# A token tower on one core: other arithmetic for the gate, the thresholds and two norms, and a new order of the work

## The chip, the core and the metric

The kernel runs on one NeuronCore of a Trainium2 chip, in one launch. The metric is the device time of the execution in microseconds (us). Five engines take part, each with its own instruction queue that it works off in order: TensorE (PE, matrix products into the eight banks of PSUM), VectorE (DVE), ScalarE (ACT), GpSimd (POOL) and SyncE (SP, which starts DMA transfers). POOL also starts the indirect transfers (scatters by row index). Engines meet through semaphores only.

## The reference

There are 16 sequences of 128 tokens with 128 features. Cut to what matters:

```python
# token block
x = emb[ids] + pos;  x = norm(x) * g1 + b1
a, g = split(conv3(x) + conv_b)                   # causal, 3 taps, 128 -> 256
h = norm(a * sigmoid(g) + x) * g2 + b2            # first norm of the loop below (0)
# spiking attention, on norm(h): second norm (1)
s_q, s_k = (norm(h) @ Wq.T >= 0.25), (norm(h) @ Wk.T >= 0.25);  s_v = (norm(h) @ Wv.T >= 0.3)
h = h + ((causal(s_q @ s_k.T)) > 0.1) @ s_v
# mixture of experts on xf = norm(h): third norm (2); top 2 of 16
h = h + xf + sum_e weight_e * (gelu(xf @ W1[e] + b1[e]) @ W2[e] + b2[e])
```

The divisor of the second norm never has to be applied: `norm(h) @ Wq.T >= 0.25` is the same as `centred(h) @ Wq.T >= 0.25 * sqrt(var + eps)`, row by row, and the kernel compares so.

## The kernel before, in words

The program has three parts.

**Front.** The 16 sequences are worked in four groups (g = 0 to 3) of four, each a 128 x 512 tile (features or tokens in the partitions). Every group passes the same steps, and each engine holds its own share of them:

- PE: `x0` (lookup by one-hot product, L876 and L877), `conva` and `convg` (the two halves of the convolution, three fp32 products each, L884), `zc` (removes the mean of u + x, L902 and L903: two products per sequence, one for u and one for x, added in PSUM), `turnb` (turns back, L914), `h0c` (removes the mean of h, L919), `qk` (L932, L933), `thr` (adds minus the threshold of each row to both, L938, L939), `v` (L944), `score` (L951), `attn` (L960), `h1c` (L919), `logits` (L975), `rank` (L983 to L991).
- ACT: `tanh` and `a` (the gate as tanh and half of the other half, L475 and L480), `sq1`, `sq2`, `sq3` (mean squares of the three norms: four ACTIVATEs per group, each with an accumulator read, L488), `h0` (L495), `xf` (L502), `copy` (L508). ACT holds one set of function tables at a time and loads another when a function needs it (ACT_TABLE_LOAD).
- DVE: `onehot`, `x1` (L611, L613), `glu` (L620), `zhat` (L629), `diag` (L635), `spikeqk` (L641, L643), `spikev` (L649), `mask` (L657), `h1` (L664), `choose` (top two experts, L677 to L696), `slot` (the row of each token in its expert's region, L701 to L706).
- POOL: `rs1`, `rs2`, `rs3` (eps and the power of each norm's mean squares, L405 and L406), and four scatter steps per group, `scatter0` to `scatter3`, of two indirect DMAs each (L414): 32 in all, which write the tokens' rows to their experts' regions in DRAM. A scatter waits for the group's `slot` and `copy`.

**The order** in each queue is fixed when the program is written: the table `STAGES` (L238 on) gives every step of every group a planned start, `front` (L257) sorts the steps that an engine has by it, and the engine's instructions are written in that order. The numbers in the table do nothing else. Semaphores make a step wait for its inputs and for the bank of PSUM that it writes; everything behind it in its queue waits too.

**Routing.** After the last `slot`, DVE makes the expert counts and the table of 48 tiles (L714 to L738), PE turns h1 back, ACT and SP start eight zero fills each, ACT takes two exponentials (L520, L521) and touches gelu once (L522), DVE makes the top-two weights (L759 to L766), and PE runs 24 products that serve nothing but its clock (L1019). SP starts the first load of a tile's rows (L337) only when all 32 scatters have landed.

**Experts.** 48 tiles of 128 rows: turn (L1031), two products (L1044, L1054), gelu (L536), the second bias (L785), one scatter by POOL per tile (L428). DVE copies each tile's W1 beforehand (L780). At the end the two parts of each token are added and stored.

Of the kernel before, what the change touches and what calls it, by code (L numbers as in the profile page):

```python
# [19 lines left out]
ALU = mybir.AluOpType  # L20
# [3 lines left out]
P = 128  # L24
# [10 lines left out]
def tower_kernel(nc, x, emb, pos, g1, b1, conv_w, conv_b, g2, b2, Wq, Wk, Wv, Wr, br, W1, fb1, W2, fb2, out):  # L35
# [26 lines left out]
    with ExitStack() as ctx:  # L62
# [3 lines left out]
        def sem(name):  # L66
# [13 lines left out]
        cols_half = sb("cols_half", [P, 2])  # L80
# [7 lines left out]
        minus_th = sb("minus_th", [P, P])  # L88
# [110 lines left out]
        cols_half_ready = sem("cols_half_ready")  # L199
# [31 lines left out]
        def by_seq(ap, n=P):  # L231
# [6 lines left out]
        STAGES = dict(onehot=(9.2, 9.9, 10.7, 13.0), x0=(10.1, 17.2, 24.2, 31.5), x1=(11.4, 18.4, 25.3, 33.5),  # L238
                      convg=(14.6, 21.6, 28.9, 37.1), conva=(13.2, 20.2, 27.5, 35.4),
                      tanh=(16.2, 23.2, 30.5, 38.7), a=(14.8, 21.8, 29.1, 37.7), glu=(17.2, 24.2, 32.7, 39.9),  # L240
                      zc=(18.2, 25.1, 33.9, 43.3), sq1=(19.4, 26.3, 35.1, 47.1), rs1=(20.9, 27.8, 36.6, 48.9),
                      zhat=(22.7, 29.6, 38.4, 52.5), turnb=(23.6, 32.5, 41.9, 54.7), h0=(24.3, 33.2, 42.6, 55.4),
                      h0c=(26.1, 34.9, 44.3, 56.4), qk=(26.6, 40.6, 52.5, 63.2), sq2=(27.6, 36.4, 45.8, 57.1),
                      rs2=(29.4, 38.2, 47.3, 60.5), diag=(32.0, 41.4, 51.8, 62.5), thr=(33.0, 42.4, 53.8, 64.2),
                      v=(30.3, 38.8, 47.3, 58.6), spikeqk=(35.1, 43.5, 54.9, 65.3),
                      spikev=(31.2, 40.6, 49.3, 64.2), score=(36.8, 45.2, 56.9, 67.0),
                      mask=(37.3, 48.6, 57.4, 67.5), attn=(38.5, 49.5, 58.4, 68.4), h1=(39.1, 51.0, 61.8, 68.9),
# [36 lines left out]
        def flat(ap):  # L284
            return ap.rearrange("p o n -> p (o n)")

        work = dict(pos=work_c, tanh=work_c, a=work_d, u=work_a, zhat=work_b, diag=work_d)

        def zero_fill(eng, e):

# [792 lines left out]
```

## Time and profile before

| | |
|---|---|
| time of the kernel before | 222.5 us, median of 3 runs (221.88 to 222.59) |
| the profiled execution | 224.36 us, its span (first to last instruction) 222.6 us, mean granted clock 0.832 |
| busy: PE, DVE, ACT, POOL | 165.8 us (74%), 84.8 us (38%), 77.9 us (35%), 103.0 us (46%) |
| chain that ended last, by engine | PE 63%, POOL 10%, issue 9%, DVE 8%, DMA 6%, ACT 2% |
| convolution, L884 | 24.4 us in 48 products |
| scatters of the front, L414 | 32.6 us in 32 instructions, 10.6 us of idle time before them |
| scatters of the experts, L428 | 47.3 us in 48 instructions |
| ACT_TABLE_LOAD | three, at L444, L475 and L522, 1.283 us each |

A line such as L414 is a line of the kernel's text. "Granted clock" is the TensorE clock that the chip let through in a stretch, as a share of 2.4 GHz: 1.00 is 2.4 GHz and 0.50 is 1.2 GHz. Matmul records overlap in a timeline; the chain of waits shows the same work end to end. A 128 x 128 fp32 product stands as two records, and so does a 128 x 512 one.

### The profile page before, as it was taken

The numbers are of one execution on the slowest core, as the hardware profiler recorded it, in microseconds if no ns is written. First come the engines' busy times: TensorE is split into PE (matmuls) and PEld (weight loads), VectorE is DVE, ScalarE is ACT, GpSimd is POOL, SyncE is SP. The second block draws the span as 40 slices with busy tenths as digits, with TensorE's granted clock in tenths as the row PEclk, the third lists the DMA queues.
The fourth block names the chain that finished last, engine by engine and source line by source line (L and its number), as shares of the span: only waits on it lengthen the run. The fifth ranks groups of instructions, "written<-read, shape, count | busy, mean of one in ns | idle before, by whom it ended". The sixth has DMA issues, their size and how long they took to land.

```text
span 222.6 us, 3532 instructions
## 1 busy us (share of the span) xinstructions
PE 165.8 (74%) x888; PEld 116.3 (52%) x888; DVE 84.8 (38%) x270; ACT 77.9 (35%) x299; POOL 103.0 (46%) x138
## 2 busy tenths in 40 slices
PE   5967689999999968868649900999999999960000
PEld 3423346484566655554536300887787799950000
DVE  2173021221616363284679520134344423220085
ACT  2100412322233442153330300365665578740150
POOL 7000002004031246767777771077777777777070
PEclk9996955969999995999555875599999999996555
DMA  3499700000000001101114511234344432100496
GB/s 69 99 347 295 273 3 0 0 0 1 0 0 3 0 1 35 39 15 36 49 36 146 161 50 49 59 104 116 101 111 123 113 107 64 30 17 12 139 240 188
DMA packets 23779, 18.00 MB, mean 81 GB/s; under 512 B 4093, under 2 KB 21571, under 8 KB 23632
## 3 DMA queue, kind: packets, MB, share of 16 engines
q1 hardware_dynamic: 20048, 12.96, 21.5%
q0 software_dynamic: 2560, 4.27, 5.8%
q10 hardware_dynamic: 1152, 0.54, 0.9%
q8 instruction: 8, 0.13, 0.3%
q14 instruction: 11, 0.09, 0.1%
HBM read 11.30 MB, written 7.51 MB: 84 GB/s over the span
## 4 chain that ended last, share of the span: by engine, by line
PE 63%; POOL 10%; issue 9%; DVE 8%; DMA 6%; ACT 2%; SPq 1%; DVEq 0%; POOLq 0%
PE bank L1054 12%; PE bank L884 11%; PE bank L1044 10%; POOL slots L414 6%; PE bank L919 5%; POOL parts L428 3%; PE bank L902 3%; PE bank L1031 3%; PE bank L876 2%; PE bank L903 2%; DMA work_a<-parts 2%; PE bank L877 2%; PE bank L932 2%; PE bank L933 2%; DVE work_c L802 2%
## 5 line engine op out<-in xcount | busy, mean ns | idle before, releaser
L428 POOL DMA_INDIRECT parts<-work_a,xt x48 | 47.3, 985 | 24.3 <-DVE work_a L785 17.3
L414 POOL DMA_INDIRECT slots<-stage,slot_of x32 | 32.6, 1019 | 10.6 <-issue 8.7
L536 ACT ACTIVATE act_hT<-bank,tile_b 128x128 f32<-128x128 f32 x96 | 30.1, 364 | 20.1 <-PE bank L1044 20.1
L405 POOL TENSOR_SCALAR meansq_e<-meansq 128x4 f32<-128x4 f32 x12 | 2.8, 233 | 70.6 <-ACT squares L488 70.6
L1054 PE MATMUL bank<-w_sb,act_hT 128*128 (+1 forms) x192 | 32.5, 292 | 1.4 <-issue 0.3
L1054 PEld LDWEIGHTS bank<-w_sb,act_hT 128*128 128x128 f32 x192 | 25.5, 193 | 7.6 <-issue 7.2
L785 DVE TENSOR_TENSOR work_a<-bank,fb_bc 128x128 f32<-128x128 f32 x48 | 14.0, 292 | 36.7 <-PE bank L1054 36.7
L884 PE MATMUL bank<-x1T,convw_sb 128*128 128x512 f32 x48 | 24.4, 658 | 1.2 <-DVE x1T L613 1.2
L488 ACT ACTIVATE squares<-bank 128x128 bf16<-128x128 f32 x48 | 12.6, 285 | 29.6 <-PE bank L903 15.3
L1031 PE MATMUL bank<-ident,xt 128*128 128x128 f32 x48 | 13.8, 288 | 11.3 <-DMA xt<-slots 11.3
L1044 PE MATMUL bank<-xtT,tile_w 128*128 128x128 f32 x128 | 21.1, 291 | 0.3 <-issue 0.3
L1044 PEld LDWEIGHTS bank<-xtT,tile_w 128*128 128x128 f32 x128 | 18.1, 205 | 0.7 <-issue 0.7
L526 ACT ACTIVATE xtT<-bank 128x128 f32<-128x128 f32 x48 | 13.3, 278 | 11.9 <-PE bank L1031 11.9
L884 PEld LDWEIGHTS bank<-x1T,convw_sb 128*128 128x128 f32 x48 | 10.0, 216 | 12.7 <-issue 12.7
L780 DVE COPY tile_w<-w_sb 128x256 f32 x32 | 10.4, 325 | 12.2 <-PE bank L1044 9.9
L1031 PEld LDWEIGHTS bank<-ident,xt 128*128 128x128 f32 x48 | 7.2, 150 | 12.1 <-DMA xt<-slots 12.1
L488 ACT ACTIVATION_READ_ACCUMULATOR squares<-bank 128x1 f32 x48 | 10.3, 215 | 0.0
L1044 PE MATMUL bank<-xtT,w_sb 128*128 128x128 f32 x64 | 9.8, 275 | 0.0
L876 PE MATMUL bank<-onehot,emb_g 16*128 16x512 f32 x8 | 5.4, 756 | 4.8 <-issue 3.1
L919 PE MATMUL bank<-centre,h1T 128*128 128x128 f32 x32 | 6.5, 364 | 3.2 <-DVE h1T L664 3.2
L406 POOL TENSOR_TENSOR scale_of<-meansq_e,minus_half 128x4 f32<-128x4 f32 x8 | 8.3, 1041 | 0.7
L902 PEld LDWEIGHTS bank<-centre,work_a 128*128 128x128 f32 x32 | 6.8, 258 | 3.2 <-issue 3.2
(184 smaller groups left out, 256.6 us busy)
## 6 DMA issues: line engine op xcount, KB each, us to landing
xt<-slots SPq DMA_DIRECT2D x48, 66.0 KB, 1.9
w_sb<-in_L_ffn_W_dram SPq DMA_DIRECT2D x1, 2048.0 KB, 9.9
fb_bc<-in_L_ffn_b_dram SPq DMA_DIRECT2D x1, 1024.0 KB, 6.2
work_b<-parts SPq DMA_DIRECT2D x4, 256.0 KB, 3.7
work_a<-parts SPq DMA_DIRECT2D x4, 256.0 KB, 5.3
out_dram<-work_c SPq DMA_DIRECT2D x4, 256.0 KB, 2.4
parts<-work_a,xt POOLq DMA_INDIRECT x48, 2.3
slots<-zero_rows SPq DMA_DIRECT2D x9, 66.0 KB, 6.0
```

Of the source, the lines that this page charges most:

```text
L414: pool.indirect_dma_start(out=slots, out_offset=bass.IndirectOffsetOnAxis(ap=slot_of[:, g, k, s:s + 1].bitcast(U32), axis=0), in_=stage[:, ...
L428: pool.indirect_dma_start(out=parts, out_offset=bass.IndirectOffsetOnAxis(ap=xt[:, u, ROW_PLACE:ROW_PLACE + 1].bitcast(U32), axis=0), in_= ...
L488: last = act.activation(blocks(squares[:, which, g, :], s), blocks(src, s), ACT.Square, scale=P ** -0.5, accum_out=meansq[:, which, g, s:s ...
L526: act.activation(xtT[:, j % HB, :], bank[j % XB][:, 0:P], ACT.Copy).then_inc(t_xT, 1)
L536: last = act.activation(act_hT[:, b, c, :], bank[2 + b][:, c * P:(c + 1) * P], ACT.Gelu, bias=tile_b1[:, c, j:j + 1])
L785: dve.tensor_tensor(y_sb[:, u, :], bank[5 + b][:, 0:D], flat(fb2_bc[:, expert_of(j), :]), ALU.add).then_inc(t_y, 1)
L884: last = pe.matmul(by_seq(bank[3 - half][:]), convw_sb[:, w, half * D:(half + 1) * D], x1T[:, g, :, w:w + L], start=(w == 0), stop=(w == T ...
L902: pe.matmul(blocks(bank[4], s), blocks(work["u"][:, g, :], s), centre[:], start=True, stop=False)
L919: last = pe.matmul(blocks(dst, s), blocks(rows[:, g, :], s), centre[:], start=True, stop=True)
L1031: pe.transpose(bank[j % XB][:, 0:P], xt[:, u, 0:D], ident[:]).then_inc(t_xT_psum, 1)
L1044: last = pe.matmul(bank[2 + b][:, c * P:(c + 1) * P], w1[:, c * P:(c + 1) * P], xtT[:, b, :], start=True, stop=True)
L1054: last = pe.matmul(bank[5 + j % 2][:, 0:D], act_hT[:, b, c, :], flat(w2_sb[:, expert_of(j), c, :]), start=(c == 0), stop=(c == 1))
```

## The change

Four pieces of arithmetic and the order of the front are changed; routing and experts have the same text.

- **Sigmoid gate.** ACT makes sigmoid(g + bias) in one ACTIVATE (`gate`). `a` is gone: `glu` on DVE reads the other half straight from PSUM, adds its bias and multiplies by the gate. The halved biases (`cols_half`) go away.
- **Sum on DVE.** `glu` has a second DVE instruction, z = u + x. `zc` has one product per sequence instead of two.
- **One threshold product.** `thr` makes the row thresholds once, in bank 0; ACT copies them out (`th`), and `spikeqk` compares Q and K with that tile in two tensor-by-tensor instructions. `v`, which writes the same bank, now waits for `th`.
- **Third norm.** `sq3a` is one ACTIVATE of 128 x 512 on ACT, and `sq3` one reduction of 128 x 512 on DVE.
- **Order.** All planned starts are new. Each queue's steps, sorted by them (step.group):

```text
POOL before: rs1.0 rs1.1 rs2.0 rs1.2 rs2.1 rs3.0 rs2.2 rs1.3 s0.0 s1.0 rs3.1 s2.0 rs2.3 s3.0 s0.1 rs3.2 s1.1 s2.1 rs3.3
             s3.1 s0.2 s1.2 s2.2 s3.2 s0.3 s1.3 s2.3 s3.3          (s = scatter)
POOL after:  rs1.0 rs2.0 rs1.1 rs2.1 rs1.2 rs3.0 s1.0 rs2.2 s0.0 rs1.3 rs3.1 s2.0 s3.0 s0.1 rs2.3 rs3.2 s3.1 s1.1 s2.1
             s2.2 s0.2 rs3.3 s1.2 s3.2 s2.3 s0.3 s1.3 s3.3
PE after:    weights x0.0 weightsc convg.0 conva.0 zc.0 x0.1 convg.1 turnb.0 conva.1 h0c.0 qk.0 zc.1 x0.2 thr.0 convg.2 v.0
             conva.2 turnb.1 score.0 h0c.1 attn.0 zc.2 x0.3 h1c.0 logits.0 qk.1 thr.1 convg.3 v.1 conva.3 turnb.2 rank.0
             score.1 h0c.2 zc.3 attn.1 qk.2 h1c.1 thr.2 logits.1 v.2 score.2 turnb.3 h0c.3 rank.1 attn.2 h1c.2 qk.3 logits.2
             thr.3 v.3 rank.2 score.3 attn.3 h1c.3 logits.3 rank.3
PE before:   x0.0 weights conva.0 convg.0 weightsc x0.1 zc.0 conva.1 convg.1 turnb.0 x0.2 zc.1 h0c.0 qk.0 conva.2 convg.2
             v.0 x0.3 turnb.1 thr.0 zc.2 h0c.1 conva.3 score.0 convg.3 attn.0 v.1 h1c.0 qk.1 logits.0 turnb.2 thr.1 zc.3
             h0c.2 score.1 v.2 rank.0 attn.1 h1c.1 qk.2 logits.1 thr.2 turnb.3 h0c.3 score.2 attn.2 v.3 rank.1 h1c.2 ...
DVE after:   onehot.0-3 x1.0 glu.0 x1.1 zhat.0 glu.1 diag.0 x1.2 zhat.1 spikeqk.0 spikev.0 glu.2 mask.0 h1.0 x1.3 diag.1
             sq3.0 zhat.2 choose.0 spikeqk.1 spikev.1 glu.3 slot.0 mask.1 h1.1 diag.2 sq3.1 spikeqk.2 zhat.3 spikev.2
             choose.1 mask.2 slot.1 h1.2 sq3.2 diag.3 choose.2 spikeqk.3 slot.2 mask.3 spikev.3 h1.3 sq3.3 choose.3 slot.3
ACT after:   weights weightsc gate.0 sq1.0 gate.1 h0.0 sq2.0 sq1.1 th.0 gate.2 h0.1 sq2.1 sq1.2 sq3a.0 th.1 xf.0 copy.0
             gate.3 h0.2 sq2.2 sq1.3 sq3a.1 th.2 xf.1 h0.3 copy.1 sq2.3 sq3a.2 xf.2 th.3 copy.2 sq3a.3 xf.3 copy.3
```

The core of the diff:

```diff
-                      rs2=(29.4, 38.2, 47.3, 60.5), diag=(32.0, 41.4, 51.8, 62.5), thr=(33.0, 42.4, 53.8, 64.2),
+                      sq2=(38.4, 54.7, 72.1, 85.9), rs2=(40.6, 56.9, 74.4, 90.6), qk=(38.2, 59.6, 74.5, 89.9),
...
-            act.activation(cols_half[:], cols[:, CA.start:CG.stop], ACT.Copy, scale=0.5).then_inc(cols_half_ready, 1)
-            act.wait_ge(cols_half_ready, 1)
...
-            def gate_tanh(g):
+            def gate(g):
                 act.wait_ge(convg_psum, g + 1)
-                act.activation(work["tanh"][:, g, :], bank[2][:], ACT.Tanh, scale=0.5,
-                               bias=cols_half[:, 1:2]).then_inc(tanh_ready, 1)
-            def gate_a(g):
-                act.wait_ge(conva_psum, g + 1)
-                act.activation(work["a"][:, g, :], bank[3][:], ACT.Identity, scale=0.5,
-                               bias=cols_half[:, 0:1]).then_inc(a_ready, 1)
+                act.activation(work["gate"][:, g, :], bank[2][:], ACT.Sigmoid, bias=cols[:, CG]).then_inc(gate_ready, 1)
...
+            def squares_of(which, full, src):
+                def run(g):
+                    act.wait_ge(full, g + 1)
+                    act.activation(work["squares"][:, g, :], src[:], ACT.Square, scale=P ** -0.5).then_inc(sq_ready[which], 1)
+                return run
...
+            def evacuate_thresholds(g):
+                act.wait_ge(th_psum, g + 1)
+                act.activation(work["threshold"][:, g, :], bank[0][:], ACT.Copy).then_inc(th_ready, 1)
...
             def glu(g):
-                dve.wait_ge(tanh_ready, g + 1)
-                dve.wait_ge(a_ready, g + 1)
-                dve.scalar_tensor_tensor(out=work["u"][:, g, :], in0=work["tanh"][:, g, :], scalar=1.0,
-                                         in1=work["a"][:, g, :], op0=ALU.add, op1=ALU.mult).then_inc(u_ready, 1)
+                dve.wait_ge(gate_ready, g + 1)
+                dve.wait_ge(conva_psum, g + 1)
+                dve.scalar_tensor_tensor(out=work["u"][:, g, :], in0=bank[3][:], scalar=cols[:, CA],
+                                         in1=work["gate"][:, g, :], op0=ALU.add, op1=ALU.mult).then_inc(u_ready, 1)
+                dve.wait_ge(u_ready, g + 1)
+                dve.tensor_tensor(by_seq(work["z"][:, g, :]), by_seq(work["u"][:, g, :]), x1T[:, g, :, PAD:],
+                                  ALU.add).then_inc(z_ready, 1)
...
-                dve.wait_ge(qk_psum, 2 * g + 1)
-                dve.tensor_scalar(spike_q[:, g, :], bank[5][:], 0.0, None, ALU.is_ge)
+                dve.wait_ge(th_ready, g + 1)
                 dve.wait_ge(qk_psum, 2 * g + 2)
-                dve.tensor_scalar(spike_k[:, g, :], bank[6][:], 0.0, None, ALU.is_ge).then_inc(spikes_ready, 1)
+                dve.tensor_tensor(spike_q[:, g, :], bank[5][:], work["threshold"][:, g, :], ALU.is_ge)
+                dve.tensor_tensor(spike_k[:, g, :], bank[6][:], work["threshold"][:, g, :],
+                                  ALU.is_ge).then_inc(spikes_ready, 1)
...
+            def sum_squares(which):
+                def run(g):
+                    dve.wait_ge(sq_ready[which], g + 1)
+                    dve.tensor_reduce(meansq[:, which, g, :], by_seq(work["squares"][:, g, :]), AX_X,
+                                      ALU.add).then_inc(ms_ready[which], 1)
+                return run
...
             def centre_z(g):
-                pe.wait_ge(u_ready, g + 1)
+                pe.wait_ge(z_ready, g + 1)
...
-                    pe.matmul(blocks(bank[4], s), blocks(work["u"][:, g, :], s), centre[:], start=True, stop=False)
-                    last = pe.matmul(blocks(bank[4], s), x1T[:, g, s, PAD:], centre[:], start=False, stop=True)
-                last.then_inc(zc_psum, 1)
+                centre_rows(bank[4], work["z"], g).then_inc(zc_psum, 1)
...
                 pe.wait_ge(diag_ready, g + 1)
-                pe.matmul(bank[5][:], minus_th[:], work["diag"][:, g, :], start=False, stop=True).then_inc(qk_psum, 1)
-                pe.matmul(bank[6][:], minus_th[:], work["diag"][:, g, :], start=False, stop=True).then_inc(qk_psum, 1)
+                pe.matmul(bank[0][:], th_all[:], work["diag"][:, g, :], start=True, stop=True).then_inc(th_psum, 1)
             def project_v(g):
-                pe.wait_ge(ms_ready[1], g + 1)
+                pe.wait_ge(th_ready, g + 1)
```

## Rows read from the trace of the kernel before

**Rows 1.** The chain that ended last: start us, us, what.
```profile
108.82 1.15 ACT squares L488 x8
...
132.63 0.96 POOL slots L414
```

**Rows 2.** Timeline of POOL: start us, us, engine line operation, [idle before <-releaser].
```profile
84.47 1.36 POOL L414 DMA_INDIRECT slots<-stage,slot_of  x1 [1.12 <-DVE slot_of L706]
...
96.06 0.23 POOL L405 TENSOR_SCALAR meansq_e<-meansq 128x4 f32<-128x4 f32 x1 [2.48 <-ACT squares L488]
...
110.06 0.23 POOL L405 TENSOR_SCALAR meansq_e<-meansq 128x4 f32<-128x4 f32 x1 [0.32 <-ACT squares L488]
110.37 1.04 POOL L406 TENSOR_TENSOR scale_of<-meansq_e,minus_half 128x4 f32<-128x4 f32 x1
...
133.90 0.96 POOL L414 DMA_INDIRECT slots<-stage,slot_of  x1 [0.30 <-issue]
```

**Rows 3.** Timeline of DVE: the first and last group's slot numbers.
```profile
83.36 0.17 DVE L706 CAST slot_of<-slot_f 128x8 int32<-128x8 f32 x1
...
115.52 0.22 DVE L706 CAST slot_of<-slot_f 128x8 int32<-128x8 f32 x1
```

**Rows 4.** TensorE in stretches: us, busy (instructions), PEclk (granted clock), DMA share, GB/s.
```profile
28.20:38.30 10.10, 9.66 (x23) 0.50 0.01 2
...
45.30:48.70 3.40, 3.40 (x17) 0.50 0.00 0
48.70:83.40 34.70, 32.67 (x171) 0.99 0.00 1
```

**Rows 5.** Timeline of PE: first group's convolutions, second group's lookup.
```profile
18.22 6.94 PE L884 MATMUL bank<-x1T,convw_sb 128*128 128x512 f32 x12 [1.18 <-DVE x1T L613]
...
28.64 2.04 PE L876 MATMUL bank<-onehot,emb_g 16*128 16x512 f32 x2 [2.70 <-issue]
```

**Rows 6.** Timeline of ACT: the loads of function tables, a copy out, the exponentials.
```profile
26.56 1.28 ACT L475 ACT_TABLE_LOAD   x1
...
60.04 0.78 ACT L495 ACTIVATE h0T<-bank,cols 128x512 f32<-128x512 f32 x1 [2.70 <-PE bank L914]
...
125.53 0.42 ACT L520 ACTIVATE exps<-shifted 128x256 f32<-128x256 f32 x1 [12.29 <-issue]
...
126.09 1.28 ACT L522 ACT_TABLE_LOAD   x1
```

**Rows 7.** The chain again: steps of PE at the high clock.
```profile
43.30 1.09 PE bank L876 x2
...
64.40 2.58 PE bank L884 x6
...
70.06 0.95 PE bank L944 x8
...
72.00 0.86 PE bank L932 x2
...
74.52 0.48 PE bank L914 x4
```

**Rows 8.** Groups by line, 10 to 115 us: busy us, mean ns.
```profile
L620 DVE SCALAR_TENSOR_TENSOR work_a<-work_c,work_d 128x512 f32<-128x512 f32 x4 | 2.8, 688 | 13.5 <-ACT work_c L475 13.5
```

**Rows 9.** Timeline of DVE: choosing experts (first, last), a reduction, an expert's weights copied.
```profile
77.36 0.21 DVE L677 TENSOR_TENSOR raw_logits<-bank,scale_of 128x64 f32<-128x64 f32 x1
...
79.77 0.17 DVE L696 TENSOR_TENSOR chosen_sum<-group_sum,chosen_sum 128x16 bf16<-128x16 f32 x1
...
118.48 0.68 DVE L728 TENSOR_REDUCE tile_expert<-done_before 128x32 f32<-128x512 f32 x1
...
128.95 0.29 DVE L780 COPY tile_w<-w_sb 128x256 f32 x1 [0.92 <-issue]
```

**Rows 10.** Timeline of PE: warming products, first expert tile.
```profile
120.70 6.85 PE L1019 MATMUL bank<-ones_b,ident_b 128*128 128x512 bf16 x24
...
140.04 1.20 PE L1044 MATMUL bank<-xtT,tile_w 128*128 128x128 f32 x4 [0.27 <-issue]
```

More of the change, by code:

```diff
@@ L232, in by_seq @@
             return ap.rearrange("p (s n) -> p s n", n=n)
[L238 to L243, printed above, removed]
-                      rs2=(29.4, 38.2, 47.3, 60.5), diag=(32.0, 41.4, 51.8, 62.5), thr=(33.0, 42.4, 53.8, 64.2),
-                      v=(30.3, 38.8, 47.3, 58.6), spikeqk=(35.1, 43.5, 54.9, 65.3),
-                      spikev=(31.2, 40.6, 49.3, 64.2), score=(36.8, 45.2, 56.9, 67.0),
-                      mask=(37.3, 48.6, 57.4, 67.5), attn=(38.5, 49.5, 58.4, 68.4), h1=(39.1, 51.0, 61.8, 68.9),
-                      h1c=(40.1, 52.0, 62.7, 70.9), logits=(41.5, 53.4, 65.1, 75.3),
-                      sq3=(40.8, 52.7, 63.4, 71.6), rs3=(42.3, 56.3, 67.2, 73.9),
-                      choose=(45.0, 58.1, 69.7, 75.9), xf=(44.1, 58.4, 69.0, 75.7),
-                      copy=(48.4, 60.1, 70.7, 77.4), rank=(48.8, 62.0, 73.5, 79.7),
-                      slot=(50.1, 63.2, 74.2, 80.4), scatter0=(51.2, 64.6, 78.0, 88.2),
-                      scatter1=(53.8, 68.8, 80.6, 90.8), scatter2=(57.9, 71.3, 83.1, 93.3),
-                      scatter3=(62.1, 75.5, 85.7, 95.9), weights=(12.5, 12.6, 12.7, 12.8),
-                      weightsc=(15.9, 15.91, 15.92, 15.93))
@@ L285, in flat @@
             return ap.rearrange("p o n -> p (o n)")
-        work = dict(pos=work_c, tanh=work_c, a=work_d, u=work_a, zhat=work_b, diag=work_d)
+        work = dict(pos=work_c, gate=work_c, u=work_a, z=work_d, zhat=work_b, diag=work_d, threshold=work_c, squares=work_a)
         def zero_fill(eng, e):
@@ L709, in _ @@
             front(onehot=find_rows, x1=make_x1, glu=glu, zhat=norm_z, diag=make_diag, spikeqk=spikes_qk,
-                  spikev=spikes_v, mask=route_mask, h1=make_h1, choose=choose, slot=slots_of)
+                  spikev=spikes_v, sq3=sum_squares(2), mask=route_mask, h1=make_h1, choose=choose, slot=slots_of)
             dve.wait_ge(count_psum, 1)
@@ L873, in lookup @@
                 else:
[L874 to L875 removed]
+                    pe.wait_ge(gate_ready, g)
+                    pe.wait_ge(u_ready, g)
                 pe.matmul(bank[2][:], emb_g[:], onehot[:, g, :], start=True, stop=True)
@@ L892, in conv_a, with centre_rows @@
                 conv(0, g, conva_psum)
+            def centre_rows(dst, rows, g):
+                for s in range(GS):
+                    last = pe.matmul(blocks(dst, s), blocks(rows[:, g, :], s), centre[:], start=True, stop=True)
+                return last
             def centre_z(g):
-                pe.wait_ge(u_ready, g + 1)
+                pe.wait_ge(z_ready, g + 1)
                 if g == 0:
@@ L915, in turn_back @@
                 last.then_inc(zT_psum, 1)
-            def centre_rows(dst, rows, g):
-                for s in range(GS):
-                    last = pe.matmul(blocks(dst, s), blocks(rows[:, g, :], s), centre[:], start=True, stop=True)
-                return last
             def centre_h0(g):
```

42 lines of the change are left out of this document (28 added, 14 removed).

## The prediction

> **What bounds the kernel now.** I read the chain that ended last first. Backwards from the end it is the expert tiles, then from 134.9 us back to 111 us nothing but POOL's scatters, and before that PE with short steps of ACT, POOL and DVE between; the last step of the front that is not a scatter is the third norm of group 3 [rows 1]. So the front has two bounds, one after the other: PE until about 110 us, then a queue of scatters. POOL's timeline says how this came about. The first scatter starts at 84.47 us, the last ends at 134.86: 50.39 us in which POOL waited for work only once for long (2.48 us) [rows 2]. POOL's queue, not PE, has the end of the front in its hands from 84.5 us on; PE decides when it may start. The DVE timeline gives that start: group 0's slot numbers are ready at 83.53 (83.36 + 0.17) [rows 3]. Then the clock of TensorE: from 28.2 to 38.3 and from 45.3 to 48.7 us the granted clock is 0.50, that is 1.2 GHz, with PE busy for 13.06 of the 13.5 us [rows 4]; ahead of the first stretch PE had idled for 2.70 us [rows 5], in which ACT loaded the table for tanh for 1.28 us [rows 6]. The second begins just after another lookup [rows 7]; from 48.7 to 83.4 us the clock is 0.99 [rows 4].
>
> Everything after the last scatter is unchanged in text, so the question is: when does group 0's `slot` come, and how long is POOL's queue from there?
>
> **POOL's queue.** Before, four power steps stand behind the first scatter (rs3.1, rs2.3, rs3.2, rs3.3); after the change six do (rs2.2 and rs1.3 come too). One is 1.35 us (110.06 to 111.41), and a scatter 1.26 with its gap (0.96 and 0.30), so 2.53 us for a step of two [rows 2]. The number of scatters and of changes between the kinds is the same. If POOL never waits, the queue is 50.39 + 2 x 1.35 - (2.48 - 0.32) = 50.9 us. The first scatter follows `slot` by 0.94 us (84.47 - 83.53).
>
> **When group 0's slot comes.** The first convolution starts when it did: `weights` moves ahead of x0.0, where PE waits for DVE anyway, and DVE's fourth one-hot ends just as x0.0 does. It ends at 25.16 us (18.22 + 6.94) [rows 5]. Sigmoid's table load now falls between the weight copies and the first gate; even done after convg.0 it ends before conva.0 does. From here I add PE's steps at the high clock in the new order. Prices from [rows 7]: lookup 1.09 + 0.86 = 1.95; half of the convolution 2.58; a step of four fp32 blocks (zc, h0c, v, h1c, logits) 0.95; a 512-wide product 0.86, so qk 1.72 and the single threshold 0.86; turnb 0.48, and attn no more than that. A 128 x 512 DVE instruction is 0.69 [rows 8].
>
> - glu.0 is now two dependent DVE instructions and PE has nothing else: 1.5 of waiting. zc.0 0.95, x0.1 1.95, then x1.1 on DVE, two instructions, again with nothing behind the lookup: 1.5. convg.1, turnb.0, conva.1: 5.64. h0c.0, qk.0, zc.1, x0.2: 5.57. x1.2: 1.5, in which thr.0 is hidden. Sum 18.6, to 43.8 us.
> - convg.2, v.0, conva.2, turnb.1: 6.59. h0.1 on ACT 0.78 [rows 6], score.0 hidden. h0c.1, attn.0, zc.2, x0.3: 4.3. h1c.0, logits.0, qk.1, thr.1: 4.5; x1.3 is hidden under these. convg.3, v.1, conva.3: 6.1. Sum 22.3, to 66.1 us.
> - glu.3 stands ahead of slot.0 on DVE: 1.4; slot.0, three small instructions, 0.9: 68.4 us.
>
> That is with the high clock throughout. The two waits of 1.5 us around a lookup look to me like those ahead of which the clock fell before, and I take the same two low stretches again: 13.06 us of PE work there would have been half as long, so 6.5 us. slot.0 at 74.9 us instead of 83.5. The bounds: 0, and all of the 35.6 us of PE work in this walk at 1.2 GHz, 35.6 us more.
>
> **The sum.** First scatter 75.8, last one's end 75.8 + 50.9 = 126.7 instead of 134.86: 8.2 us less.
>
> **Can the supply keep up?** Counted from slot.0 (t): rs3.1 ends at t + 10.6 (two steps of scatters, three power steps, gaps). choose.1 then takes 2.6 [rows 9], mask.2 0.69, slot.1 0.9, so t + 14.8; s0.1 is up at t + 16. h1.2, h1c.2, the square and the sum end at t + 18.5 (t + 20 at the low clock); rs2.3 and rs3.2 are through at t + 21.2, five more steps of scatters at t + 34.1. From rs3.2's end group 3 needs choose.2 2.6, spikeqk.3 1.4, slot.2 0.9, mask.3 0.69, spikev.3 0.69, attn.3, h1.3 0.69, h1c.3, square and sum 1.4: some 10 us, 14 with the low clock, so t + 31 to t + 35. rs3.3 is therefore at most about 1 us late; I take 0.
>
> **Edits that cost nothing, and their cover.** Two ACTIVATEs in place of tanh and `a`: the gate (bounds 0.6 to 0.78, the copy out of h0 has the latter [rows 6]) is done while conva runs. `th` adds the wait diag, thr, th, v: in groups 0 to 2 a half of the convolution or other groups' products stand between; in group 3 ACT's xf.2 stands ahead of th.3, and the loss falls under POOL's backlog. The comparison with a tile has two tensor inputs, one in PSUM, as h1 has: about 0.69, with 0.6 to 0.8 as bounds. The third norm goes from 1.15 us of ACT [rows 1] to about 0.69 on ACT and 0.68 on DVE, a reduction's row [rows 9]: 0.3 more delay, which counts only in group 3 and there under the backlog. Without the backlog these would cost up to 3 us.
>
> **After the scatters.** Less queue behind slot.3 means less cover for the routing. Before, the first tile's first product came 5.18 us after POOL's end (140.04 against 134.86 [rows 2, 10]), and the first W1 copy ended 13.5 us after slot.3 (129.24 against 115.74 [rows 3, 9]). After rs3.3 six steps remain: 15.5 us, so the first product is 20.7 us behind rs3.3's end; slot.3 is 4.3 behind it as before, the copy at 17.8, or 19.1 with one more table load. For there is one more: the trace has no load ahead of the exponentials, only one for gelu right behind them [rows 6]. The Trainium skill (ScalarE: Activation LUTs, Table sets: the hidden batching unit) says why and speaks against the sigmoid: tanh and exp can share a set, sigmoid is listed in another than exp, so exp would have to load again. The trace agrees as to tanh; for sigmoid no run here shows it yet. By its 2.66 us for a switch, drain included, the copy would be at 20.5, still 0.2 before the product. So the load is hidden by 1.6 us; that cover gone, each us shows.
>
> The products that warm PE end at slot.3 + 11.8 [rows 3, 10], now 4.6 us before the first tile instead of 12.5; if the clock is still high there, the first tile, of which L1044 alone took 1.20, loses up to 1.5 us. I take 0.5 (bounds 0 and 1.5).
>
> Altogether 8.7 us less. The profiled execution is 224.4 us, 222.6 of span and 1.8 around it, and would become 215.7; it lies 1.9 above the median of the runs, so against the median of 222.5 the forecast is **213.8 us**.
>
> **Rivals.**
> - *The clock stays high* (15%). For it: from 48.7 to 83.4 us, over two more lookups, the clock was 0.99 [rows 4], and nothing waits for a table load any more. Against: the 1.5 us waits sit beside lookups. slot.0 at 68.4, 6.5 us earlier, and the first tile warm: 206.5 us.
> - *Supply runs short* (14%). The scatters start early, but the power steps of later groups stand behind them on POOL, and groups 2 and 3 have no convolution left to fill PE, so their short steps run at 1.2 GHz. Against: before, rs3.3 started 26.5 us after slot.0, and it is not due until 34.1. With POOL idle for 4 us in all: 218 us.
> - *PE stays at 1.2 GHz through groups 1 to 3* (9%; the other side). Place: the lookups of groups 1 to 3, where DVE's z and x1 are now on PE's path and the clock falls each time. It decides from 15.2 us of loss in place of the 6.5 (6.5 and the 8.7): then slot.0 is at 83.6, as before, and nothing is gained. At 20 us, just over half of the 35.6: 227 us. Against: before, the clock was low for 13.5 of the 55 us from 28.2 to 83.4, with as many lookups [rows 4].
> - *The forecast* 62%; its own range 209.5 to 217.5.
>
> If sigmoid's set lacked Square or Identity, each gate would bring two loads of 1.28, mostly under convolutions: 0 to 2 us, inside the range.
>
> A measurement of this kernel can tell about 0.3%, 0.7 us, from no change. Faster by more: all of the forecast, the clock rival, most of supply: 0.88. Slower: most of the third rival and a tail: 0.08. Same: 0.04. The range 207.0 to 219.5 takes in the first four us of supply and most of the clock rival, and leaves out the slower one.
>
> **What would show it.** First scatter at 75 to 77 us and POOL without waits of over 1 us to its last scatter's end near 127; a low stretch of clock around group 1's lookup; zc records halved, a table load ahead of the exponentials, and W1's copy before the first tile's product. It is wrong if slot.0 comes after 80 us, or if POOL idles for several us after its first scatter, or if the first tile waits for DVE or ACT.

## The result, and the profile after

The changed kernel took 212.4 us (median of 4 runs, 210.7 to 215.0) against 222.6: a ratio of 0.953, 95% interval [0.944, 0.962]. The forecast was 213.8 us, in a range of 207.0 to 219.5. Run again later, it took 210.9 to 216.6 us (6 runs); the median of all ten is 215.2. Its executions come in two kinds, four of 210.7 to 213.6 us and six of 215.0 to 216.6, and below a median is of all runs of a kernel, a ratio with its interval of the faster kind alone, against the kernel before run beside them. The profiled execution is 211.25 us with a span of 209.5; a second one, from the later runs, is 216.49 with 214.6. Below, a kernel's time given with a ratio or a range is its median; all other times are of profiled executions.

First the two ends of the front. DVE's timeline, the slot numbers of group 0 and of group 3, which were done at 83.53 and 115.74 [rows 3]:

```profile
69.23 0.17 DVE L720 CAST slot_of<-slot_f 128x8 int32<-128x8 f32 x1
...
108.77 0.32 DVE L720 CAST slot_of<-slot_f 128x8 int32<-128x8 f32 x1
```

POOL's timeline from the first scatter to the last one, with the only wait of over 1 us in it and the power step of group 3's third norm (compare [rows 2]):

```profile
70.34 1.23 POOL L414 DMA_INDIRECT slots<-stage,slot_of  x1 [9.70 <-DVE slot_of L720]
...
86.02 0.96 POOL L414 DMA_INDIRECT slots<-stage,slot_of  x1 [1.01 <-DVE slot_of L720]
...
102.94 0.95 POOL L414 DMA_INDIRECT slots<-stage,slot_of  x1 [0.30 <-issue]
103.92 0.25 POOL L405 TENSOR_SCALAR meansq_e<-meansq 128x4 f32<-128x4 f32 x1
104.26 1.04 POOL L406 TENSOR_TENSOR scale_of<-meansq_e,minus_half 128x4 f32<-128x4 f32 x1
...
119.81 0.95 POOL L414 DMA_INDIRECT slots<-stage,slot_of  x1 [0.30 <-issue]
```

The sum that this power step takes, in DVE's timeline:

```profile
102.17 0.69 DVE L663 TENSOR_REDUCE meansq<-work_a 128x4 f32<-128x512 f32 x1 [2.80 <-ACT work_a L488]
```

Group 0's slot numbers come 14.1 us earlier, the last scatter ends at 120.76 instead of 134.86, also 14.1 earlier, and the queue between takes 50.4 us in both (after the change with two power steps more in it and shorter waits). So the whole gain of the front is made ahead of slot.0. The span shrinks by 13.1 us: 1.0 is given back behind the scatters.

What became of the time ahead of slot.0 is in TensorE's stretches of before and after, each from 25 us to its slot.0 (us, busy us and instructions of each engine, granted clock of TensorE, DMA share, GB/s). Before:

```profile
25.00:83.50 58.50, 53.28 (x231) 33.49 (x229) 19.70 (x47) 19.26 (x82) 10.10 (x16) 0.88 0.03 10
```

After:

```profile
25.00:69.40 44.40, 40.76 (x170) 23.13 (x171) 21.01 (x49) 13.46 (x54) 7.60 (x12) 0.96 0.03 11
```

PE is busy for 12.5 us less there, because it has less to do (231 recorded instructions become 170) and because it runs at 0.96 instead of 0.88; it idles 3.6 us instead of 5.2. The waits that the forecast put there, in PE's timeline:

```profile
25.64 1.16 PE L910 MATMUL bank<-centre,work_d 128*128 128x128 f32 x8 [1.64 <-DVE work_d L626]
...
30.27 4.34 PE L898 MATMUL bank<-x1T,convw_sb 128*128 128x512 f32 x6 [1.57 <-DVE x1T L615]
...
34.88 2.74 PE L898 MATMUL bank<-x1T,convw_sb 128*128 128x512 f32 x6
...
44.60 2.84 PE L898 MATMUL bank<-x1T,convw_sb 128*128 128x512 f32 x6 [0.51 <-DVE x1T L615]
```

Half a convolution takes 2.74 us; the one at 30.27 takes 4.34, for after its wait of 1.57 the clock is low, in this profile the only time between the end of group 0's convolution and slot.0:

```profile
24.00:30.00 6.00, 3.07 (x12) 1.63 (x12) 2.67 (x4) 1.14 (x8) 1.28 (x2) 0.99 0.36 140
30.00:34.00 4.00, 3.73 (x5) 1.70 (x6) 0.81 (x2) 0.00 (x0) 0.00 (x0) 0.59 0.02 4
34.00:40.00 6.00, 6.00 (x24) 3.37 (x23) 1.44 (x2) 2.50 (x10) 0.22 (x1) 1.00 0.00 0
```

In the profile of the later run there are two such stretches, and slot.0 comes at 74.17, the last scatter's end at 125.54:

```profile
30.00:34.00 4.00, 2.43 (x4) 0.85 (x4) 2.04 (x3) 0.11 (x2) 1.28 (x2) 0.56 0.02 4
34.00:40.00 6.00, 6.00 (x14) 2.63 (x13) 0.00 (x0) 1.36 (x2) 0.00 (x0) 0.72 0.00 0
...
46.00:52.00 6.00, 5.49 (x9) 2.19 (x9) 3.24 (x5) 0.60 (x1) 0.91 (x1) 0.72 0.00 0
```

One program, 4.8 us apart at slot.0 and 5.2 in time; 2.1 of the 4.8 lie in the first convolution, which ended at 24.00 and 26.13, and the rest in the stretches behind it. That is most of the spread of 210.7 to 216.6 us, and the reason why experiments of 1 to 4 us are read below from a stretch at one clock, not from medians alone.

After the scatters, ACT has the one table load more, ahead of the exponentials; DVE's first copy of W1 and PE's first tile follow [rows 6, 9, 10]:

```profile
118.61 1.28 ACT L522 ACT_TABLE_LOAD   x1 [11.47 <-issue]
119.90 0.42 ACT L522 ACTIVATE exps<-shifted 128x256 f32<-128x256 f32 x1
...
120.46 1.28 ACT L524 ACT_TABLE_LOAD   x1
```
```profile
123.33 0.29 DVE L794 COPY tile_w<-w_sb 128x256 f32 x1 [0.92 <-issue]
```
```profile
113.99 7.64 PE L1030 MATMUL bank<-ones_b,ident_b 128*128 128x512 bf16 x24
...
126.04 1.19 PE L1055 MATMUL bank<-xtT,tile_w 128*128 128x128 f32 x4 [0.39 <-ACT xtT L528]
```

The copy is done at 123.62, 2.4 us ahead of the product, which comes 5.28 us behind POOL's end (before: 5.18). The 1.0 us that is given back lies at the very end. There the loads of the expert results and the sums behind them, first before, then after:

```profile
205.40 0.98 POOL L428 DMA_INDIRECT parts<-work_a,xt  x1 [0.30 <-issue]
...
209.68 2.88 SPq L345 DMA_DIRECT2D work_a<-parts  x4
...
214.94 4.90 DVE L802 SCALAR_TENSOR_TENSOR work_c<-work_a,w_top,work_d 128x128 f32<-128x128 f32 x16
```
```profile
190.94 0.98 POOL L428 DMA_INDIRECT parts<-work_a,xt  x1 [0.30 <-issue]
...
195.22 4.12 SPq L345 DMA_DIRECT2D work_a<-parts  x4
...
201.41 5.06 DVE L816 SCALAR_TENSOR_TENSOR work_c<-work_a,w_top,work_d 128x128 f32<-128x128 f32 x16 [0.61 <-DMA work_a<-parts]
```

From POOL's last store to the end it is 16.2 us before and 17.6 after: the same four loads took 4.12 us instead of 2.88. In the other profiles they took 2.5 to 4.2 us, in the old order 2.68 and 3.95, and from POOL's last scatter to the end it was 87.4 to 90.1 us (before: 87.7). So the 1.0 us lies within what these transfers vary by from profile to profile; what makes them vary is not shown.

### The profile page after: what moved, and what is told of

The parts are those of the page before. It is cut to its first block, busy times and chain, and to the rows that moved or that the text cites. A ratio compares the mean times of both kernels' runs of the same rounds, so it can differ in the third digit from the quotient of the medians.

```text
span 209.5 us, 3435 instructions
## 1 busy us (share of the span) xinstructions
PE 155.3 (74%) x848; PEld 108.0 (52%) x848; DVE 89.2 (43%) x278; ACT 76.9 (37%) x271; POOL 103.1 (49%) x138
## 4 chain that ended last, share of the span: by engine, by line
PE 52%; POOL 19%; issue 9%; DVE 8%; DMA 7%; ACT 2%; SPq 1%; DVEq 0%; POOLq 0%
PE bank L1065 13%; POOL slots L414 12%; PE bank L898 11%; PE bank L1055 10%; PE bank L910 4%; POOL parts L428 3%; POOL scale_of L406 3%; DMA work_a<-parts 3%; PE bank L1042 3%; PE bank L890 2%; DVE work_c L816 2%; PE bank L891 2%; DMA slots<-stage,slot_of 1%; DVE x1T L615 1%; PE bank L826 1%
## 5 line engine op out<-in xcount | busy, mean ns | idle before, releaser
L1055 PE MATMUL bank<-xtT,tile_w 128*128 128x128 f32 x128 | 20.6, 285 | 0.4 <-ACT xtT L528 0.4
L898 PEld LDWEIGHTS bank<-x1T,convw_sb 128*128 128x128 f32 x48 | 9.7, 214 | 14.1 <-issue 10.3
L480 ACT ACTIVATE squares<-bank 128x128 bf16<-128x128 f32 x32 | 8.4, 281 | 12.9 <-PE bank L910 12.8
L794 DVE COPY tile_w<-w_sb 128x256 f32 x32 | 9.8, 306 | 4.0 <-issue 2.3
L623 DVE SCALAR_TENSOR_TENSOR work_a<-bank,cols,work_c 128x512 f32<-128x512 f32 x4 | 3.0, 751 | 17.5 <-PE bank L898 17.5
L549 ACT ACTIVATE work_c<-work_b,w_top 128x128 f32<-128x128 f32 x12 | 3.9, 391 | 14.0 <-DMA work_b<-parts 13.8
L1055 PEld LDWEIGHTS bank<-xtT,w_sb 128*128 128x128 f32 x64 | 8.4, 192 | 0.0
L808 DVE SCALAR_TENSOR_TENSOR work_d<-work_b,w_top,h0T 128x128 f32<-128x128 f32 x4 | 2.2, 552 | 14.0 <-DMA work_b<-parts 14.0
```

Of the source, the lines that this page charges most:

```text
L480: last = act.activation(blocks(squares[:, which, g, :], s), blocks(src, s), ACT.Square, scale=P ** -0.5, accum_out=meansq[:, which, g, s:s ...
L794: dve.tensor_copy(tile_w1[:, j % WB, :], flat(w1_sb[:, expert_of(j), :])).then_inc(t_w1, 1)
L898: last = pe.matmul(by_seq(bank[3 - half][:]), convw_sb[:, w, half * D:(half + 1) * D], x1T[:, g, :, w:w + L], start=(w == 0), stop=(w == T ...
L1055: last = pe.matmul(bank[2 + b][:, c * P:(c + 1) * P], w1[:, c * P:(c + 1) * P], xtT[:, b, :], start=True, stop=True)
```

## The experiments

The theory: from the first scatter on POOL's queue sets the end of the front, and slot.0, which PE's order decides, sets its start; the new arithmetic helps by what it takes off PE ahead of slot.0. The first two runs separate order and arithmetic.

**The new order with the old arithmetic.** before.py with the table of stages of the changed kernel (a's stage put just ahead of glu).

```diff
-        STAGES = dict(onehot=(9.2, 9.9, 10.7, 13.0), x0=(10.1, 17.2, 24.2, 31.5), ...
+        STAGES = dict(onehot=(13.8, 14.5, 15.2, 16.0), x0=(14.7, 27.1, 41.1, 56.0), ...
```

> The new order with the old arithmetic (tanh and a on ACT, two products per sequence in zc, two threshold products, the third norm's squares on ACT). Queue theory (the front ends 50 to 51 us after group 0's slot numbers, and that slot decides): the old arithmetic puts about 2.5 us of zc, 1 us of threshold products and nothing net of the gate ahead of slot.0, so slot.0 near 73 us and a time near 216 us. Work theory (the time fell because PE, ACT and DVE have less to do, the order only shuffles): 221 to 222.5 us. Tail theory (what counts is that 12 scatters instead of 18 stand behind the last power step): 215 us whatever slot.0 does.

216.8 us, ratio 0.975 [0.971, 0.980]. The last slot row of group 0 and the last scatter:

```profile
74.22 0.17 DVE L706 CAST slot_of<-slot_f 128x8 int32<-128x8 f32 x1
```
```profile
124.11 0.96 POOL L414 DMA_INDIRECT slots<-stage,slot_of  x1 [0.30 <-issue]
```

The order alone brings slot.0 9.1 us earlier and the time 5.6 us down, with every zc still of eight products. The work theory is out. The tail theory, 215 us whatever slot.0 does, is too near to 216.8 to be put out by this time, but the two profiles of the changed kernel put it out: there slot.0 comes 4.8 us later with the same tail, and the time rises by 5.2.

**The new arithmetic in the old order.** after.py with the old table; diag, thr, th and v lie a little otherwise, as th needs its place.

```diff
-        STAGES = dict(onehot=(13.8, 14.5, 15.2, 16.0), x0=(14.7, 27.1, 41.1, 56.0), ...
+        STAGES = dict(onehot=(9.2, 9.9, 10.7, 13.0), x0=(10.1, 17.2, 24.2, 31.5), ...
```

> The new arithmetic in the old order (the threshold steps moved only as far as the wait of v on th demands). Queue theory: PE's savings ahead of slot.0 are some 5 to 6 us, a wait of v.0 on the thresholds takes 1 to 2 back, so slot.0 near 79 us and 217 to 219 us. Work theory: nearly the whole gain, 213 to 214 us. Tail theory: 18 scatters behind the last power step as before, so little gain, 220 to 222 us.

226.5 us, ratio 1.021 [1.016, 1.026]: slower than before, which no theory gave. PE's timeline shows why: each lookup waits for u. First the lookups of groups 2 and 3 before (that of group 1 waited 2.70 us [rows 5]), then the three of this run:

```profile
43.30 1.09 PE L876 MATMUL bank<-onehot,emb_g 16*128 16x512 f32 x2 [0.39 <-issue]
...
57.44 1.12 PE L876 MATMUL bank<-onehot,emb_g 16*128 16x512 f32 x2
```
```profile
29.61 2.04 PE L889 MATMUL bank<-onehot,emb_g 16*128 16x512 f32 x2 [3.53 <-DVE work_a L622]
...
44.11 1.09 PE L889 MATMUL bank<-onehot,emb_g 16*128 16x512 f32 x2 [1.22 <-DVE work_a L622]
...
60.75 1.09 PE L889 MATMUL bank<-onehot,emb_g 16*128 16x512 f32 x2 [1.53 <-DVE work_a L622]
```

u now reads bank 3 in PSUM itself, where ACT's copy `a` did, so the next lookup, which writes that bank, waits for DVE, and DVE for the gate. On ACT the copies of the weights, the table load and the gate stand one behind the other after the convolution, as tanh did before:

```profile
26.69 1.28 ACT L472 ACT_TABLE_LOAD   x1
27.99 0.69 ACT L472 ACTIVATE work_c<-bank,cols 128x512 f32<-128x512 f32 x1
```

The three waits are 6.28 us together, 3.2 more than before. slot.0 comes at 86.82 us, 3.3 later than before, though PE has less to do: from 25 us to its slot.0 it is busy for 50.4 us instead of 53.3, and idles 11.4 instead of 5.2. The saving is eaten by waits that the old order makes with the new arithmetic, half of them at the lookups.

**The same, with the gate early.** To test that cause, two moves in the old order: weights and their products ahead of the first convolution, and each gate's half of the convolution, with the gate, first.

```diff
-  convg=(14.6, 21.6, 28.9, 37.1), conva=(13.2, 20.2, 27.5, 35.4), ... weights=(12.5, ...), weightsc=(15.9, ...), gate=(16.2, ...)
+  convg=(13.2, 20.2, 27.5, 35.4), conva=(14.6, 21.6, 28.9, 37.1), ... weights=(9.95, ...), weightsc=(12.5, ...), gate=(14.5, ...)
```

> The new arithmetic in the old order, with two moves: the weight copies and their products go ahead of the first convolution, and the gate's half of each convolution goes ahead of the other half, so that table load and gate lie under the second half. Theory for why the arithmetic alone was slower (226.5): in the old order lookup 1 waits for u, and ahead of u on ACT stand the copies 0.6, the table load 1.28 and the gate 0.69. Then lookup 1's wait falls from 3.5 to about 1.6 us, those of lookups 2 and 3 from 1.2 and 1.5 to about 0.7, and the time from 226.5 to about 223. Rival (the wait is for DVE's own steps): lookup 1's wait stays over 3 us and the time within 1 us of 226.5.

224.9 us (223.1 to 226.8), ratio 1.016 [1.004, 1.028]. The first lookup's wait is 1.00 us, the second's 0.57, the third's still 1.53. slot.0 is at 80.01, 6.8 us earlier, but the last scatter only 3.9, and the median only 1.7 where 3.5 was expected. The theory was right on the first two waits, wrong on the third, and missed what comes next: in the old order POOL then runs dry behind its first scatter.

```profile
87.60 0.23 POOL L404 TENSOR_SCALAR meansq_e<-meansq 128x4 f32<-128x4 f32 x1 [1.62 <-DVE meansq L662]
...
94.38 0.23 POOL L404 TENSOR_SCALAR meansq_e<-meansq 128x4 f32<-128x4 f32 x1 [2.87 <-ACT squares L479]
...
111.21 0.23 POOL L404 TENSOR_SCALAR meansq_e<-meansq 128x4 f32<-128x4 f32 x1 [2.66 <-DVE meansq L662]
```

That is the rival of the short supply, in a kernel without the new order. The new order does two things: it starts the queue early, and it feeds it.

**Idle products that hold the clock.** after.py with six bf16 products of no use at three places where PE waits: behind the weights, the first convolution, and group 1's lookup.

```diff
+                    fill(6, 3)             # at the end of weights
...
+                if g == 0: fill(6, 7)      # at the end of conv_a
...
+                if g == 1: fill(6, 7)      # at the end of lookup
```

> The changed kernel with six idle products (bf16, 512 wide) on PE in each of three places where it waits for DVE: before the first lookup, before zc.0 and after the second lookup. Clock theory (the low stretches at the first convolution and around group 1's lookup come from these waits and cost 1.8 us each, more in runs where a second stretch follows): granted clock 1.00 there, slot.0 2 to 3.5 us earlier, 209 us, and less spread between runs. Rival (the lookups themselves or chance set the clock): the same low stretches, 212 to 214 us.

211.2 us (209.7 to 212.8), ratio 0.951 [0.946, 0.955]. In its profile the first half of group 1's convolution takes 2.84 us instead of 4.34, and from the end of the first convolution to slot.0 the clock is at 1.00:

```profile
31.83 2.84 PE L901 MATMUL bank<-x1T,convw_sb 128*128 128x512 f32 x6 [0.17 <-DVE x1T L615]
```
```profile
69.31 0.17 DVE L720 CAST slot_of<-slot_f 128x8 int32<-128x8 f32 x1
```

From the end of the first convolution (25.55) to slot.0 (69.48) it is 43.93 us; in the changed kernel 45.40 (24.00 to 69.40), and 48.04 in its second profile (26.13 to 74.17). The low clock costs 1.5 and 4.1 us there. Against the first profile nothing is gained in time, since the first convolution ended 1.6 us later; against the median of the ten runs it is 4.0. So the clock theory was right on the lookup and not on the first convolution (7.09 us here), and its 209 us and earlier slot.0 did not come. That the idle products hold the clock at the lookup is borne out by the other profiles of the new order: from 30 to 34 us the granted clock is 0.50 to 0.66 in all five without them, and 1.00 in five of the six with them (0.59 in the sixth).

**The changed kernel again, on the chip of the runs above.** Unedited.

> The changed kernel itself, as the yardstick for the others of this call: 212.4 us by the earlier runs, 210.5 to 215. If the spread comes from a second low stretch of the clock in some runs, this profile's slot.0 and its time move together.

Its median there was 215.7 us. Its profile is the second one above: a second low stretch, and slot.0 and the time later together, as expected.

**The new order, the old arithmetic and the idle products**, to price the arithmetic at an even clock (the same three edits on the first experiment's kernel).

> The new order with the old arithmetic, plus the same three stretches of six idle bf16 products as in the run with fills, which keep the clock high around group 1's lookup. It measures the arithmetic in the new order at an even clock, against the run with fills (211.2 us). Theory that the arithmetic saves PE work ahead of slot.0: three zc steps of four products more (0.95 us each) and two 512-wide threshold products more (0.86 each), so slot.0 is 4.5 us later than with fills (74 us) and the time about 215.5. Rival (the 4.4 us between the new order alone and the changed kernel were a different clock): slot.0 at 70 to 71.5 and 211.5 to 213 us.

215.3 us (211.7 to 218.5), ratio 0.963 [0.950, 0.977]. The runs are far apart; the profiled one had the high clock from 16 us to past slot.0:

```profile
17.24 5.39 PE L887 MATMUL bank<-x1T,convw_sb 128*128 128x512 f32 x12 [0.69 <-DVE x1T L613]
```
```profile
69.97 0.17 DVE L706 CAST slot_of<-slot_f 128x8 int32<-128x8 f32 x1
```

This profile's slot.0 (70.14) and time (211.68) lie where the rival put them, but its first convolution ended 2.9 us ahead of that in the run with fills. From the convolution's end (22.63) to slot.0 it is 47.51 us, against 43.93. At one clock the new arithmetic is worth 3.6 us of the start; 4.5 was expected. Not all of it reaches the end of the front: with the old arithmetic POOL doesn't wait for slot.1 (with fills 1.16 us), its queue is 49.7 us instead of 50.5, and 2.7 us are left. The medians don't price the arithmetic: they are 4.1 us apart here, but 1.1 us (216.8 and 215.7) in the two kernels of this order without idle products that were run beside each other.

**One part of the arithmetic undone at a time, with the idle products.** The second norm's sum on PE again:

```diff
-                centre_rows(bank[4], work["z"], g).then_inc(zc_psum, 1)
+                for s in range(GS):
+                    pe.matmul(blocks(bank[4], s), blocks(work["u"][:, g, :], s), centre[:], start=True, stop=False)
+                    last = pe.matmul(blocks(bank[4], s), x1T[:, g, s, PAD:], centre[:], start=False, stop=True)
+                last.then_inc(zc_psum, 1)
```

> The kernel with fills (211.2 us, slot.0 at 69.5 us in its profile), with the second norm's sum back on PE: eight products per group in zc again, and no add on DVE. Theory of the walk: zc is 0.95 us longer in each of the three groups ahead of slot.0 (2.85), and DVE's add of 0.78 goes from the path of group 0 and from glu.3 just ahead of slot.0 (1.56): slot.0 about 1.3 us later, the time about 212.5. Rival (DVE's add and its wait cost what the products save): slot.0 within 0.5 us of that of fills, at the same clock.

The threshold by two products, added into the q and k banks:

```diff
-                pe.matmul(bank[0][:], th_all[:], work["diag"][:, g, :], start=True, stop=True).then_inc(th_psum, 1)
+                pe.matmul(bank[5][:], th_all[:], work["diag"][:, g, :], start=False, stop=True).then_inc(qk_psum, 1)
+                pe.matmul(bank[6][:], th_all[:], work["diag"][:, g, :], start=False, stop=True).then_inc(qk_psum, 1)
```

> The kernel with fills, with the threshold back as two products per group added into the q and k banks, compared with zero, and no threshold copied by ACT. Theory of the walk: one 512-wide product of 0.86 us more in thr.0, of which the wait of 0.5 for x1.2 hides a part, and one in thr.1: slot.0 about 1.2 us later, the time about 212.4. Rival (the single product saved PE time that nothing waited for): slot.0 within 0.3 us, the time the same.

The third norm's mean squares on ACT:

```diff
-  sq3a=squares_of(2, h1c_psum, bank[1]), ... sq3=sum_squares(2),
+  sq3a=mean_squares(2, h1c_psum, bank[1]),
```

> The kernel with fills, with the third norm's mean squares again four ACT instructions with accumulation per group, and no sum on DVE. Theory: the change of the third norm moves some 0.3 us, hidden beside the first scatter and under POOL's backlog: slot.0 and the queue of some 50.5 us stay, the time within 0.7 us of 211.2 at the same clock. Rival (the norm's delay of group 0 or 3 is on the path): 0.5 to 2 us either way, and a wait of POOL for DVE or ACT ahead of rs3.3 that is not there with fills.

Medians: 213.4, 210.2 and 210.6 us (ratios 0.952 [0.943, 0.960], 0.946 [0.942, 0.950], 0.944 [0.937, 0.952]). From the convolution's end to slot.0 the sum undone takes 45.31 us (26.13 to 71.44) and the threshold undone 44.84 (24.00 to 68.84), both without a low stretch: 1.4 and 0.9 us more than the 43.93. So the sum is priced as expected, the threshold a little under, from one profile each. Of the sum's 1.4, POOL's queue takes 0.8 back: without DVE's add it is 49.7 us, with no wait for slot.1. The times, of another chip than that of the kernel with fills, don't show the threshold: in its profile the first convolution ended 1.6 us earlier than in that of the kernel with fills. The third norm undone had a low stretch in its profile and is no use for that measure, but it keeps the queue of 50.6 us (72.36 to 122.97), and POOL waits for nothing that it didn't wait for: hidden, as expected. What the sum and the threshold leave of the 3.6, 1.3 us, would be the gate's (`a` off the path) and the third norm's together; the gate was not run by itself.

**POOL's queue longer.** The power twice in the six steps behind the first scatter:

```diff
+                    if (which, g) in ((1, 2), (0, 3), (2, 1), (1, 3), (2, 2), (2, 3)):
+                        link(pool.tensor_tensor(scale_of[:, which, g, :], meansq_e[:, which, g, :], exponent[:], ALU.pow))
```

> The changed kernel, with the power instruction issued twice in each of the six power steps that POOL runs behind its first scatter (rs2.2, rs1.3, rs3.1, rs2.3, rs3.2, rs3.3); the second result is the same. Queue theory (POOL's queue sets the end of the front from the first scatter on): six more instructions of 1.04 us stand in the queue; the one wait of 1.01 us in it closes, so it grows from 50.4 to about 55.7 us, slot.0 stays where it is, and the time rises by 5 to 6.5 us. Rival (supply sets the end, POOL has slack): 0 to 3 us, and new waits of POOL for DVE.

221.7 us, no different from before (1.001 [0.989, 1.013]). The queue:

```profile
76.03 1.23 POOL L416 DMA_INDIRECT slots<-stage,slot_of  x1 [9.71 <-DVE slot_of L722]
...
131.98 0.96 POOL L416 DMA_INDIRECT slots<-stage,slot_of  x1 [0.31 <-issue]
```

56.9 us instead of 50.4: 6.5 more for six instructions, and all of it is in the time: this profile took 223.18 us, 6.7 more than the changed kernel's second one, whose slot.0 is 0.9 us earlier; by medians it is 6.0 over the 215.7 of the later runs. The wait for slot.1 did not close, for slot.1 is late by the same powers.

**POOL's queue shorter.** The powers left out; DVE adds epsilon.

```diff
-  front(rs1=power_of(0, minus_half), rs2=power_of(1, plus_half), rs3=power_of(2, minus_half), **scatter_of)     # POOL
+  front(rs1=power_of(0), rs2=power_of(1), rs3=power_of(2), onehot=find_rows, ...     # DVE
```

> The changed kernel, with the powers left out: the scale of each norm is the mean square plus epsilon, added by DVE in an instruction of some 0.1 us, so the numbers differ; POOL has nothing behind its first scatter but the 32 scatters. Queue theory: six steps of 1.35 us go, the queue shrinks from 50.4 to at least 42.3 us, and slot.0 comes up to 1 us earlier because three powers of 1.35 us go from its path: 6 to 9 us faster. Rival (the supply of group 3 is as late as the queue): POOL waits for DVE ahead of group 3's scatters, and the gain is under 4 us.

206.7 us (204.3 to 210.2). The queue is 44.8 us (69.85 to 114.63), 5.6 shorter, not 8.1:

```profile
83.12 0.96 POOL L405 DMA_INDIRECT slots<-stage,slot_of  x1 [3.00 <-DVE slot_of L718]
...
94.11 0.96 POOL L405 DMA_INDIRECT slots<-stage,slot_of  x1 [1.00 <-DVE slot_of L718]
```

Both theories have a part: without 8.1 us of powers POOL gets ahead of the slot numbers of groups 1 and 2 and waits, though not ahead of group 3's, as the rival had it. The queue is the bound of the changed kernel, and the supply is close behind it. How close, this run doesn't say, for without the powers the supply is faster too: slot.1 comes 13.4 us behind slot.0 here, and 15.8 in the changed kernel.

**A faster version.** The kernel with fills, epsilon added by ACT (third norm: DVE) ahead of POOL, three idle products more ahead of the first convolution, and 38 warming products instead of 24.

```diff
-                    link(pool.tensor_scalar(meansq_e[:, which, g, :], meansq[:, which, g, :], LN_EPS, None, ALU.add))
...
+                    act.activation(meansq_e[:, which, g, :], meansq[:, which, g, :], ACT.Copy, bias=LN_EPS).then_inc(...)
...
-        WARM = 24
+        WARM = 38
```

> The kernel with fills, with three more edits for a faster version: epsilon is added by ACT (by DVE in the third norm) ahead of POOL, so a power step on POOL is one instruction instead of two; three idle products more ahead of the first convolution; and 14 more of the idle products that keep PE warm before the first tile. Queue theory: six steps behind the first scatter lose 0.31 us each, the queue shrinks from 50.5 to some 48.6 us; slot.0 stays within 0.5; the first tiles start at the high clock for up to 1 us: 208 to 209.5 us. Rival (supply is now as late as the queue): POOL waits for DVE over 1 us ahead of group 2's or 3's scatters, and 210.5 to 212 us.

208.9 us (207.7 to 209.7), ratio 0.939 [0.935, 0.943]: faster than both kernels, and by its ratio than the one with fills (0.951 [0.946, 0.955]), which ran on another chip. On its own chip the nearest is the one with the threshold undone, 210.2 us.

```profile
71.04 1.20 POOL L414 DMA_INDIRECT slots<-stage,slot_of  x1 [9.85 <-DVE slot_of L726]
...
118.72 0.96 POOL L414 DMA_INDIRECT slots<-stage,slot_of  x1 [0.30 <-issue]
```

The queue is 48.6 us, as expected; what the other two edits gave was not run apart. The start was not clean: in this profile a low stretch of clock came back at 44 to 48 us.

## Why the prediction was right

- **Two bounds, one after the other.** Right. Six powers more lengthened the end of the front by 6.5 us, six additions less shortened it by 1.9, and the kernels in the new order that left POOL's work alone have queues of 49.7 to 50.6 us.
- **The queue: 50.9 us.** It was 50.4 in both profiles. The two power steps more were there; the wait for slot.1, 1.01 us in the first, was not foreseen.
- **The walk at the high clock: 43.2 us** from the first convolution's end to slot.0 (25.16 to 68.4). With the clock held it was 43.9. Its waits were 1.64, 1.57 and 0.51 us where 1.5, 1.5 and 0.64 (1.5 less the hidden thr.0) stood in the text.
- **The same two low stretches, 6.5 us.** Mis-sized. They cost 1.5 us in the first profile and 4.1 in the second; there the first convolution, which the text took to end as before, lost some 2 us more (8.29 us instead of 6.42), and so slot.0 came to 74.17 against a forecast of 74.9. The rival in which the clock stays high took 15%; the first profile lies most of the way to it, slot.0 1.0 us behind its 68.4. What the text should have said is that both happen with one program: 212.4 and 215.7 us are its medians on two occasions, and 213.8 lies between. That the forecast came within 1.4 us of the first median is partly luck: for the profiled execution it had 215.7, and the two took 211.25 and 216.49; the first scatter, due at 75 to 77 us, came at 70.34 and 75.11.
- **The rival on the slow side** needed 15.2 us of low clock. It did not come in any profile of the changed kernel; the nearest thing to it, waits of lookups for DVE, came in the old order, at 226.5 us.
- **Supply.** Right for the changed kernel: group 3's third sum is done at 102.86 (102.17 + 0.69), and POOL takes it up at 103.92, when the scatters ahead are through. The margin is 1.06 us, and the rival has its case in the old order with the gate early.
- **Edits at nothing.** The third norm is hidden, shown by undoing it. The gate and th made no wait of PE in groups 0 to 2 other than those named.
- **The load ahead of the exponentials.** It came, 1.28 us, hidden by 2.4 us instead of 1.6. The Trainium skill (ScalarE: Activation LUTs, Table sets: the hidden batching unit) lists sigmoid in another set than exp, and the trace agrees. The Trainium skill (ScalarE: Activation LUTs, What ACT_TABLE_LOAD costs) gives 2.66 us for a switch with a drain; the trace shows only the load, for the exponentials start 0.01 us behind it.
- **The warm first tile, -0.5 us.** Wrong. The warming products end 4.4 us before the first tile, and its first product took 1.19 us, at a granted clock of 0.50 as before. The 0.5 us did not come, and 1.0 us was given back at the end, which no step had. In the faster version, with products up to 121.3 us, the first one took 0.68, and the clock fell right after it: 0.50 from 126 to 128 us.

What the text did not see is how the parts lean on each other: it added the order and the arithmetic as one walk, which gave the right sum, but the arithmetic by itself is a loss of 2%, the order by itself a gain of 2.5%, and the sum on DVE, which brings slot.0 earlier, makes POOL wait for slot.1.

## What to carry to other kernels

Look for the engine whose queue closes a stage, and ask which single result opens that queue: an edit pays if it brings that result earlier, and an order pays twice if it feeds the queue as well. An arithmetic that lets another engine read a PSUM bank later is a change of order, for the next writer of that bank waits; price it in the order in which it will run. Where two profiles of one program differ by more than the edit, compare a stretch between two events at one granted clock.

## What the runs showed of the hardware

The first convolution, the same six products (twelve records) behind nearly the same preamble, took 5.39 us in one profile and 8.35 in another; the granted clock in it was 1.00 and 0.64. Which it is differs from run to run of one kernel (6.42 and 8.29 in the changed one), and idle products ahead of it did not settle it (5.39 to 8.35 with them).

A scatter's issue on POOL is 0.96 us, 1.10 behind a power, but 1.50 and 1.24 where DVE ran 128 x 512 instructions on two tiles in SBUF in the same time (at 74.44 and at 110.68 us). The changed kernel's second profile has 1.50 and 1.25 at the same two scatters. That DVE is the cause was not tested.
